# A sequence-mixing layer with a feed-forward layer: pipelining over blocks, norms applied in PSUM, rows moved by TensorE

## The edit

The program of each block is cut in two. The half `gh` 0 of block b+1's products and norms, its value, its coefficient rows and their running products are done during block b's operands; the half `gh` 1 is done beside block b's own recursion. W_bc no longer lies in SBUF whole: a ring of four tiles is loaded from memory in every block. Products go through two PSUM banks of 512 columns, 8 units per half, instead of two slots of 1024 columns. The reciprocal norms stay f32 and are spread by f32 matmuls from a selection matrix, without the split in bf16 parts; DVE multiplies them in PSUM and works on from there. The rows of `ub` and of the chunk inputs `kin` are moved between partitions by matmuls with the identity and then copied by ACT in whole, instead of by 32-row copies. Outputs are split in a local part and a part from the states; the mask of the scores is one operation per half instead of four. POOL loses the product with S for E and one with S for the c operand, and adds contiguous tiles.

```diff
-        w_bc = sb("w_bc", [P, 2, NQ * NH * NS])
+        w_ring = sb("w_ring", [P, 4, 2 * 4 * P])
...
+            def weights(b, gh):
+                for q in range(4):
+                    k = 4 * gh + q
+                    if not isinstance(b, int) or 16 * b + 2 * k > 6:
+                        sp.wait_ge(w_mm, 16 * b + 2 * k - 6)
+                    sp.dma_start(w_ring[:, q, :], a["w_bc"][k]).then_inc(w_slot[q], 16)
...
+            def products(b, gh):
+                def sums(u):
+                    q = u // 2
+                    pe.wait_ge(sq_ready, 16 * b + 8 * gh + u + 1)
+                    for i in range(2):
+                        g4 = 2 * (u % 2) + i
+                        mm = pe.matmul(ps[32 * q:32 * q + 32, 4, 0:TB], band[:, 28 - 4 * g4:60 - 4 * g4],
+                                       sq[:, u % 2, TB * i:TB * i + TB], start=(g4 == 0), stop=(g4 == 3))
+                    mm.then_inc(nrm_mm, 1)
+                pe.wait_ge(v_ready, 2 * b + 2)
+                for u in range(8):
+                    q = u // 2
+                    if u % 2 == 0:
+                        pe.wait_ge(w_slot[q], 32 * b + 16 * gh + 16)
+                    if u >= 2:
+                        pe.wait_ge(raw_ready, 16 * b + 8 * gh + u - 1)
+                    weights = w_ring[:, q].rearrange("p (h c) -> p h c", h=2)
+                    for i in range(2):
+                        g4 = 2 * (u % 2) + i
+                        for half in range(2):
+                            mm = pe.matmul(ps[:, 6 + u % 2, TB * i:TB * i + TB], weights[:, half, P * g4:P * g4 + P],
+                                           V[:, half, :], start=(half == 0), stop=(half == 1))
+                    mm.then_inc(w_mm, 1)
+                    if u:
+                        sums(u - 1)
+                sums(7)
...
+            def scale(b, k):
+                gh, q = k // 4, OPERAND[k % 4]
+                if k == 0:
+                    pe.wait_ge(coef_used, 10 * b + 10)
+                    pe.wait_ge(rt_step, 4 * b + 2)
+                elif k == 1:
+                    pe.wait_ge(ub_ready, 4 * b + 4)
+                    pe.wait_ge(dtv_used, b + 1)
                 else:
...
-            def scale(b, k):
-                q, gh = ORDER[k]
-                if k in (0, 4):
-                    pe.wait_ge(rt3_ready, 8 * b + k + 4)
-                    pe.wait_ge(rt_step, RT * b + (7 if k == 0 else RT))
-                if k == 0:
-                    pe.wait_ge(dtv_used, b + 1)
-                if k in (2, 3):
-                    pe.wait_ge(raw_ready, 8 * b + 5 + k)
-                if AFTER[k]:
-                    pe.wait_ge(normed, 8 * b + AFTER[k])
+                    pe.wait_ge(ec, EC * b + FREE[k])
+                if k == 4:
+                    pe.wait_ge(rt_step, 4 * b + 4)
+                rows = slice(32 * q, 32 * q + 32)
                 for g4 in range(4):
-                    rows = P * (4 * (q % 2) + g4)
-                    mm = pe.matmul(slot(SLOT[k])[:, TB * g4:TB * g4 + TB], sel3[:, rows:rows + P],
-                                   rt3[:, 2 * gh + q // 2, :],
+                    mm = pe.matmul(slot(k % 2)[:, TB * g4:TB * g4 + TB], pick[rows, P * g4:P * g4 + P], rt[rows, gh, :],
                                    start=True, stop=True)
                 mm.then_inc(r_mm, 1)
...
+            def own_values(b):
+                pe.wait_ge(vt_ready, b + 1)
+                for gh in range(2):
+                    for r in range(4):
+                        for j in range(4):
+                            g4 = (j + r) % 4
+                            col = CH * DH * (4 * gh + g4)
+                            mm = pe.matmul(ps[32 * j:32 * j + 32, 2, col:col + CH * DH],
+                                           ident[:, 32 * g4:32 * g4 + 32], VT[:, gh, :, DH * j:DH * j + DH],
+                                           start=True, stop=True)
+                mm.then_inc(ub_mm, 1)
...
+                pe.wait_ge(kraw_ready, 2 * b + gh + 1)
+                by_group = ps[:, 6, :].rearrange("p (a g d) -> p a g d", g=4, d=DH)
+                for r in range(4):
+                    for j in range(4):
+                        g4 = (j + r) % 4
+                        mm = pe.matmul(by_group[32 * j:32 * j + 32, :, g4, :], ident[:, 32 * g4:32 * g4 + 32],
+                                       kraw[:, :, DH * j:DH * j + DH], start=True, stop=True)
+                mm.then_inc(kin_mm, 1)
...
+            def first_half(b, before):
+                dt_rows(b)
+                if before:
+                    chunk_inputs(b - 1, 1)
+                    scores(b - 1, 1)
+                    outputs_local(b - 1)
+                else:
+                    pe.wait_ge(raw_ready, 16 * b + 8)
+                dt_inner(b)
+                products(b, 1)
+                own_values(b)
+                scale(b, 0)
+                scale(b, 1)
+                if before:
+                    outputs_state(b - 1, {4: lambda: scale(b, 2), 7: lambda: scale(b, 3)})
+                else:
+                    scale(b, 2)
+                    scale(b, 3)
+            def second_half(b, before, after):
+                gate(b)
+                if before:
+                    projection(b - 1)
+                if after:
+                    value(b + 1)
+                    d_rows(b + 1)
+                scale(b, 4)
+                chunk_inputs(b, 0)
+                scale(b, 5)
+                scores(b, 0, {4: lambda: scale(b, 6)})
+                scale(b, 7)
+                if after:
+                    pe.wait_ge(gm_ready, 2 * b + 1)
+                    products(b + 1, 0)
...
-                dve.reciprocal(rt[rows, :], rt[rows, :]).then_inc(rt_step, 1)
-                dve.wait_ge(rt_step, n + 2)
-                n += 2
-                dve.tensor_copy(rt_hi[rows], rt[rows, :]).then_inc(rt_step, 1)
-                dve.wait_ge(rt_step, n + 1)
-                dve.tensor_tensor(rt[rows, :], rt[rows, :], rt_hi[rows], ALU.subtract).then_inc(rt_step, 1)
-                dve.wait_ge(rt_step, n + 2)
-                dve.tensor_copy(rt_mid[rows], rt[rows, :]).then_inc(rt_step, 1)
-                dve.wait_ge(rt_step, n + 3)
-                for q in (2 * part, 2 * part + 1):
-                    qr = slice(NH * q, NH * q + NH)
-                    dve.tensor_tensor(rt3[2 * NH:3 * NH, q, :], rt[qr, :], rt_mid[qr], ALU.subtract).then_inc(rt_step, 1)
-            def normed_slots(b, k0, k1):
-                for k in range(k0, k1):
-                    q, gh = ORDER[k]
-                    dve.wait_ge(r_mm, 8 * b + k + 1)
-                    dve.tensor_tensor(raw[:, q, gh], raw[:, q, gh], slot(SLOT[k]), ALU.mult).then_inc(normed, 1)
...
+                dve.reciprocal(rt[:, part, :], rt[:, part, :]).then_inc(rt_step, 1)
+            def operands(b, gh, after_e=lambda: None, after_t=lambda: None, after_scale=lambda: None):
+                n, r = EC * b + EH * gh, 8 * b + 4 * gh
+                A, B = over_time(slot(0)), over_time(slot(1))
+                def step(out, x, y):
+                    dve.tensor_tensor(out, x, y, ALU.mult).then_inc(ec, 1)
+                dve.wait_ge(r_mm, r + 1)
+                step(slot(0), raw[:, 0, gh], slot(0))
+                dve.wait_ge(ec, n + 1)
+                step(A, A, steps(pd, gh, 0))
+                dve.wait_ge(ec, n + 2)
...
+                step(over_time(E[:, 1, gh]), A, steps(S[:, 0], gh, 0))
+                step(over_time(E[:, 0, gh]), A, steps(S[:, 1], gh, 0))
+                after_e()
+                dve.wait_ge(r_mm, r + 2)
+                step(slot(1), raw[:, 1, gh], slot(1))
+                dve.wait_ge(ec, n + 5)
                 if gh == 1:
...
+                    dve.wait_ge(ec_pool, EP * b + 2)
+                step(over_time(T0), B, steps(Z[:, 0], gh, 1))
+                step(over_time(T1), B, steps(Z[:, 1], gh, 1))
+                after_t()
+                dve.wait_ge(r_mm, r + 3)
+                step(slot(0), raw[:, 3, gh], slot(0))
+                dve.wait_ge(ec, n + 8)
+                step(over_time(raw[:, 3, gh]), A, steps(S[:, 0], gh, 1))
+                dve.wait_ge(r_mm, r + 4)
+                step(slot(1), raw[:, 2, gh], slot(1))
+                dve.wait_ge(ec, n + 10)
+                step(over_time(raw[:, 2, gh]), A, steps(S[:, 1], gh, 1))
+                after_scale()
+                step(B, B, steps(pi, gh, 1))
+                dve.wait_ge(ec, n + 12)
+                dve.wait_ge(y_mm, 8 * b)
+                step(over_time(C[:, 0, gh]), B, steps(Z[:, 0], gh, 1))
+                step(over_time(C[:, 1, gh]), B, steps(Z[:, 1], gh, 1))
...
+            def block_steps(b, before, after):
+                def between_blocks():
+                    if before:
+                        gated(b - 1)
+                def scores_in():
+                    mask_scores(b, 0)
+                hooks = {2: lambda b: row_scales(b, 0), 13: turn_values}
+                if before:
```

(140 more changed lines are left out.)

479 lines of the change are left out of this document (174 added, 305 removed).

## The program it belongs to

```python
def attn(x, W_in, dw_weight, dw_bias, W_bc, W_out, skip, A_log, dt_bias):   # x is layer-normed
    proj = x @ W_in.T                                   # gate 256, value 256, params 64
    value = silu(dw_bias + causal_conv4(value_raw, dw_weight))
    dt = clip(softplus(params[..., 0] + dt_bias), 1e-4, 0.1)
    kd = 0.5 * sigmoid(params[..., 1]);  A = exp(A_log)
    bc = (value @ W_bc.T).reshape(Bsz, Tlen, H, 4, N)   # 4096 outputs per token
    bc = bc / (sqrt(sum(bc * bc, axis=-1, keepdims=True)) + 1e-8)
    Bz, Bx, Cz, Cx = bc[..., 0, :], bc[..., 1, :], bc[..., 2, :], bc[..., 3, :]
    def step(z, s):                                     # for every t
        S = 1 / (1 + dt * kd + dt * dt * A)
        z = S * (z - dt * A * s + dt * Bz * u)
        s = s + dt * z + dt * Bx * u
        y = sum_n(Cz * z) + sum_n(Cx * s)
    return ((y + skip * value) * silu(gate)) @ W_out.T
x = x + attn(layernorm(x), ...)
x = x + ffn(layernorm(x), ...)                          # 128 -> 512 -> 128, gelu, low-rank terms
```

## Where the time went without the edit

| what (profiled execution) | value |
|---|---|
| time of this execution, and its span | 1208.41 us, 1206.5 us |
| busy: PE, DVE, ACT, POOL | 794.7 us (66%), 941.4 us (78%), 537.9 us (45%), 444.1 us (37%) |
| mean granted TensorE clock | 0.772 of full speed |
| DVE recursion, L953 and L957, 512 operations each | 149.5 and 147.5 us |
| DVE splits of the reciprocals, L978, L980, L982, L986 | 5.4, 6.7, 4.6, 13.4 us |
| DVE products with recursion results, L1000, six forms | 100.0, 51.9, 39.9, 21.4, 19.6, 19.6 us (144 operations) |
| DVE idle before L920 and before L925 | 24.4 us (until ACT L659), 40.2 us (until ACT L663) |
| ACT copies of squares and products, L693 and L694 | 65.5 and 65.2 us, 64 operations each |
| PE scores, L479 | 139.1 us, 8192 instructions |

### Its profile

How to read it: one execution, slowest core, us unless ns; L and a number is a source line. 1 busy time by engine, 2 the same in 40 slices (tenths; PEclk the granted TensorE clock), 3 DMA queues, 4 the chain that set the end, 5 groups by cost and what they waited for, 6 DMA issues and landing times.

```text
span 1206.5 us, 37203 instructions
## 1 busy us (share of the span) xinstructions
PE 794.7 (66%) x15792; PEld 617.3 (51%) x15792; DVE 941.4 (78%) x1879; ACT 537.9 (45%) x1005; POOL 444.1 (37%) x517
## 2 busy tenths in 40 slices
PE   2429553896359773895459783796449773695488
PEld 2326443665357553664347562564347563563366
DVE  5668797959796797949797697958887697958851
ACT  2246334563525434554535534454435534364043
POOL 2000651335250560426350570516441560516540
PEclk9769775996569875797659875897659975797579
DMA  6100000000000000000000000000000000000001
GB/s 228 58 1 1 7 2 3 3 0 14 2 4 1 12 4 3 2 1 14 2 4 1 1 15 2 3 1 14 2 4 2 1 13 3 3 1 25 3 4 36
DMA packets 10179, 15.05 MB, mean 12 GB/s; under 512 B 2080, under 2 KB 8368, under 8 KB 9616
## 3 DMA queue, kind: packets, MB, share of 16 engines
q1 hardware_dynamic: 10000, 12.45, 3.2%
HBM read 9.77 MB, written 2.49 MB: 10 GB/s over the span
## 4 chain that ended last, share of the span: by engine, by line
PE 34%; DVE 30%; issue 17%; ACT 9%; POOL 8%; DMA 1%; DVEq 0%; POOLq 0%; SPq 0%; ACTq 0%
PE ps L420 18%; PE ps L433 9%; DVE C L1000 5%; DVE pi L911 3%; DVE raw L1000 3%; ACT pd L659 3%; DVE raw L993 3%; ACT pi L663 3%; DVE E L1024 2%; POOL st_all L834 2%; DVE raw L901 2%; ACT vb L748 2%; POOL st_all L829 2%; POOL raw L809 2%; DVE pi L927 2%
## 5 line engine op out<-in xcount | busy, mean ns | idle before, releaser
L420 PE MATMUL ps<-V,w_bc 128*128 128x256 f32 x1024 | 235.2, 384 | 23.5 <-DVE AB L931 23.5
L479 PE MATMUL ps<-C,raw 32*32 32x32 f32 x8192 | 139.1, 235 | 130.1 <-issue 68.5
L420 PEld LDWEIGHTS ps<-V,w_bc 128*128 128x128 f32 x1024 | 191.1, 191 | 59.1 <-issue 34.1
L479 PEld LDWEIGHTS ps<-C,raw 32*32 32x32 f32 x8192 | 128.9, 138 | 145.3 <-issue 144.8
L803 POOL TENSOR_TENSOR E<-raw,ZS 128x1024 f32<-128x1024 f32 x16 | 54.2, 3385 | 366.6 <-DVE raw L1000 366.6
L953 DVE TENSOR_TENSOR rec_t<-AB,ZS 128x128 f32<-128x128 f32 x512 | 149.5, 331 | 0.7
L957 DVE TENSOR_TENSOR ZS<-ZS,rec_t 128x128 f32<-128x128 f32 x512 | 147.5, 327 | 0.6
L748 ACT ACTIVATE vb<-raw 32x128 f32<-32x128 f32 x256 | 78.6, 307 | 150.1 <-POOL raw L837 96.2
L693 ACT ACTIVATE C<-ps 128x1024 f32<-128x1024 f32 x64 | 65.5, 1024 | 148.2 <-PE ps L420 148.0
L993 DVE TENSOR_TENSOR raw<-raw,ps 128x1024 f32<-128x1024 f32 x64 | 76.4, 1214 | 69.8 <-PE ps L406 69.7
L497 PE MATMUL ps<-ub,E 128*32 128x32 f32 x2048 | 33.9, 242 | 136.7 <-DVE raw L1052 68.7
(11 more groups left out here) (158 smaller groups left out, 1670.2 us busy)
## 6 DMA issues: line engine op xcount, KB each, us to landing
w_bc<-in_w_bc SPq DMA_DIRECT2D x2, 2048.0 KB, 10.6
x_scratch<-raw SPq DMA_DIRECT2D x1, 1024.0 KB, 3.9
xt<-in_x SPq DMA_DIRECT2D x8, 128.0 KB, 4.0
out_y<-C SPq DMA_DIRECT2D x4, 256.0 KB, 2.3
x<-x_scratch SPq DMA_DIRECT2D x7, 128.0 KB, 2.9
coef<-in_sel SPq DMA_DIRECT2D x1, 512.0 KB, 5.1
w_conv<-in_conv_w SPq DMA_DIRECT2D x1, 512.0 KB, 4.5
w_bc<-in_w SPq DMA_DIRECT2D x2, 256.0 KB, 2.7
```

Source lines behind the costliest of these rows:

```text
L420: mm = pe.matmul(slot(k % 2)[:, TB * g4:TB * g4 + TB], w_bc[:, half, col:col + P], V[:, half, :], start=(half == 0), stop=(half == 1))
L479: mm = pe.matmul(ps[rows, 4 + bank, L * m:L * m + L], EF[comp][rows, gc, :], C_rows[rows, comp, gc // CH, gc % CH, :], start=(comp == 0), ...
```

## Forecast, written ahead of the run

VectorE and the waits in its serial order were taken as the bound. Per block 14 + 23 - 25 = 12 us gained, some 90 us over eight, a bit less in first and last: 1120 us, range 1045 to 1185.

## On the chip

The kernel now needs 11.3% more time.

The changed kernel took 1350.01 us (median of 4 runs, 1342.02 to 1354.41) against 1211.31 us for the kernel before on the same chip; the ratio is 1.1133, with a 95% interval of 1.107 to 1.1196. One block lasts 156.9 us, from the first product of one block's operands to the next one's (587.83 to 744.73 us), where it lasted 137.3 us.

What follows compares the result with a forecast made beforehand.

Steps and rivals of the forecast that it cites:

- VectorE's saved work: VectorE, per block: row moves 3.5 us and splits 3.8 us go, operand products take 34 us instead of 41; 14 us saved.
- Most of that is off the path, or already in these waits: TensorE's growth of some 20 us a block, from spreading matmuls and row moves, was given no further cost.
- the sum: Per block: 14 us of work saved plus 23 us of old waits, less 25 us of new waits, 12 us gained.
- For the coefficients' step rows: Step rows stand behind the next block's first products, 22 us of TensorE; VectorE has 11 us to do, waits 11 us.
- For the gated outputs: New VectorE wait at the gated outputs, 3 us a block.
- After the second reciprocals: New VectorE wait for the scale after the second reciprocals, 2 to 3 us a block.
- For the mask of the scores: The mask waits for scores, which stand behind chunk inputs and their moves: about 8 us a block.
- The price of a spreading group: Spreading on TensorE: one bf16 instruction becomes two f32, 5.8 us a block to 15 us (64 at 0.23 us).
- The rival named: TensorE becomes the bound at low clock, delaying products, scores, scales 15 us a block; about 1300 us, chance of slower 0.11.
- the 125 us that the prediction amounts to: Length of one block after the change: 137.3 us before, less the 12 us a block forecast as gained.

## Afterwards

### Why the prediction was wrong

The prediction said faster, 1120 us; the kernel was slower, 1350 us.

**The main cause.** After the change VectorE waits for TensorE, which works its queue in order: its waits grew by 35 us in each block. The largest piece of what was added to that queue are the f32 matmuls that spread the norms over the state rows. They took 46.7 us of TensorE as bf16 and 180.6 us as f32. With that alone put to bf16 (and the rest of the change kept), the kernel took 1264.8 us instead of 1350.0: 85 of the 139 us lost. The second piece is the order. With the step rows (two selections that VectorE's coefficients begin with) moved from behind the next block's half of the products to its middle, the kernel took 1291.7 us, 58 us less; with both edits 1233.9 us, 116 of the 139 us. A third edit, the residual and the skip product earlier in VectorE's order, brought it to 1192.9 us, below the 1211 us of the kernel before. TensorE is not full after the change, though (119.9 of the 156.9 us of a block): what binds is the order in which the two engines hand over to each other.

**VectorE's saved work: right.** The prediction took 14 us a block from VectorE (row moves, splits, fewer and plainer operand products). In the block read, one from the middle of each trace, it was busy 111.5 us before and 96.95 us after: 14.5 us. The three pieces named measured 14.7 us (3.5, 3.8 and 7.4), and a product in PSUM took 1222 ns, as 1.21 us was assumed. That the whole agrees too is in part luck: the skip product cost 3.0 us a block more than before (last section), and the recursion 1.7 us less.

**"Most of that is off the path, or already in these waits": the step that failed.** The prediction saw TensorE grow by some 20 us a block and put it at nothing in the sum. It grew by 25.7 us in the block read (94.2 to 119.9). VectorE's waits went not from 23 to 25 us a block, as the sum had it, but from 24.0 to 59.0, by then all of them for TensorE. That is the whole loss of a block: 137.3 - 14.5 + 35.0 = 157.8, and it took 156.9 us.

The blocks are not all of it. Between the two profiled executions lie 146 us. From VectorE's coefficients of the first block to those of the last it took 1050.8 us instead of 941.1, 110 of them; before that, these first coefficients began at 98.0 us instead of 66.6, after a wait of 30.7 us for TensorE, which now has the first half of the first block's products ahead of their step rows. The sum had no term for this start. With bf16 spreading and earlier step rows the stretch from first to last was down to 936.2 us, below that of the kernel before, and the first coefficients still began at 96.4: the 23 us by which that execution was longer than the one of the kernel before come from the start.

**Each wait against what was foreseen.**

- For the coefficients' step rows: 11 us foreseen, 25.6 measured. The products and their sums took 26.5 us, not 22, in part since their first two units ran at the lower clock (6.26 us for 16 instructions, 1.99 us for 8 later on). A spreading group of 3.8 us stood ahead of them, and 7.5 us of idle time and rows behind them.
- For the first spread norms of a block: nothing foreseen, 9.9 us measured. From the chunk inputs and scores of the block before over the second half of the products to these norms TensorE takes longer than VectorE's recursion. TensorE itself stood idle for 6.4 us in there, because VectorE masked those scores only at 713.9 us, 5 us after they were done.
- For the gated outputs: 3 us foreseen, 9.4 measured. Two spreading groups of 3.78 us each are put inside the outputs.
- After the second reciprocals: 2 to 3 us foreseen, 7.7 measured. The next block's value waits for the skip product, and the coefficient rows for the value, and they stand ahead of the norms on TensorE. With the residual and the skip product earlier this wait was 3.9 us, but the next one, for the scores, grew from 6.5 to 9.6, and the kernel gained 20 us.
- For the mask of the scores: 8 us foreseen, 6.5 measured.

**The price of a spreading group.** The prediction took 64 instructions at 0.23 us, 15 us a block, 9 more than in bf16; they took 180.6 / 8 = 22.6, 17 more. A group of eight f32 instructions took 1.99 us at the clock of 1.00 and 3.78 at 0.50, and four of the eight groups of a block ran at the lower clock. In bf16, the four instructions of a group took 0.60 and 1.03 us. So bf16 to f32 cost 3.3 and 3.7 times as much, not the two that the count of instructions suggests. The Trainium skill, FP8 and Floating Point Precision, section TensorE Precision Notes, has f32 as four passes through the array; the traces agree roughly, with 3.3 to 3.7.

**The rival named was the one that came, but for its clock.** It said that TensorE could become the bound at a low clock and push every product, score and scale later, 15 us a block more; it was 19.6 us a block. Its 1300 us was 50 short, and 20 of these are its own sum (15 us over eight blocks on 1211 make 1330). The mean clock fell from 0.772 to 0.751 only, so a lower clock of the whole is not what brought it. The chance of 0.11 looks low in hindsight. By busy time alone there was room, 94 us of TensorE in a block of 137, but 20 us more of it stand in one order with the things that VectorE waits for.

**In the kernel before** the same growth cost less. With each bf16 spreading matmul issued four times there, the spreading took 104 us more, TensorE's busy time rose by 79 us and the kernel took 39 us more, 49% of that; with the f32 spreading of the changed kernel put to bf16, 122 us of TensorE gave back 85, 70%.

**Still open.** With bf16 spreading and earlier step rows a block still took 139.9 us, against the 125 us that the prediction amounts to. VectorE waited 47.6 us of it, 23 for scores. Nearly half of what the earlier step rows gained is the recursion running faster, not a shorter wait. The start was not tried either: there the step rows stand behind all of the first products in every version. Nor was an earlier mask for the scores of the block before. The part that the row moves on TensorE have in it (24.3 us for the chunk inputs and 13.3 us for the values over the span) was not tried by itself, nor was what the lower clock costs as such.

### What to carry to other kernels

When an engine at 78% is relieved by giving work to one at 66%, write the receiver's queue down in order for one period, with every hand-over, before summing what the first one saves: here VectorE's 14.5 us were real and TensorE's queue took them back more than twice. Price a matmul by its type and by the clock of the stretch in which it will stand; a group of four small f32 selection matmuls between two dependent vector operations cost 1.99 to 3.78 us where its bf16 form cost 0.60 to 1.03. And put the few short rows that the other engine waits for in the middle of the long independent batch in an in-order queue, not behind it. Do not take a shorter wait for time gained: with the step rows early, 12.6 of the 21.5 us that their wait lost in a block came back as the wait for the scores. And count the start apart from the blocks: what a pipeline does ahead for the next block, it has to do before the first one too.

### What the runs showed of the hardware

**A vector operation with a scalar waited for GpSimd.** The skip product (one tile from SBUF and a scalar per partition) took 431 ns before the change and 1917 ns after it, with the same code. The timeline of the kernel after:

```profile
616.54 2.35 POOL L868 TENSOR_TENSOR C<-C,raw 128x1024 f32<-128x1024 f32 x1 [16.66 <-DVE C L1030]
617.51 0.41 DVE L1101 TENSOR_TENSOR xn_pad<-ps,xt 128x256 f32 x1
617.85 3.64 DVE L1085 TENSOR_SCALAR YG<-V,skip 128x256 f32<-128x256 f32 x2
...
618.84 2.40 POOL L870 TENSOR_TENSOR C<-C,raw 128x1024 f32<-128x1024 f32 x1
621.34 0.27 DVE L1020 TENSOR_SCALAR rt<-rt 128x256 f32<-128x256 f32 x1
```

The first of the two ends 0.2 us after GpSimd's first sum (618.9) and the second 0.3 us after its second (621.2), while a VectorE operation that reads PSUM and SBUF (L1101) kept its 0.41 us beside the same sum. With the residual and the skip product moved ahead of GpSimd's sums, and nothing else changed, it was fast again:

```profile
598.53 0.41 DVE L1101 TENSOR_TENSOR xn_pad<-ps,xt 128x256 f32 x1
598.86 0.70 DVE L1085 TENSOR_SCALAR YG<-V,skip 128x256 f32<-128x256 f32 x2
```

The Trainium skill, SBUF — State Buffer, section SBUF: two separate sides, tells of a port pair that VectorE in some modes and GpSimd take as an exclusive lock for a whole instruction; these rows agree with it.

The wait did not vanish with the move. Of the 23.9 us that the skip product lost over the span (29.5 to 5.6), 10.2 came back at the next operation with a scalar, the one on the roots (L1020, 5.3 to 15.5 us, 330 to 969 ns each), which now came beside GpSimd's sums.

**The recursion's small operations were slower beside GpSimd.** These multiplications with both inputs in SBUF (L1001, 128x128) in two stretches of the changed kernel, with their busy time and number:

```profile
694.00:714.00 20.00, 7.76 (x20) 0.50 0.02 4
714.00:741.00 27.00, 10.52 (x44) 0.88 0.20 62
```

They took 388 ns each in the first stretch, where GpSimd was busy 17.1 of 20 us, and 239 ns in the second, where it was busy 3.3 of 27. In the kernel before it was 373 and 241 ns. So when GpSimd's work falls into a time in which VectorE waits anyway, VectorE's busy time falls by itself; so read, that is the 27 us of the recursion with the step rows early.

**TensorE stood at the lower clock where it had short matmuls and waits.** It was granted 0.50 from 688 to 714 us, where TensorE was busy 13.4 of 26 us with short matmuls and waits, and 1.00 from 661 to 681 us, where it was busy 18.6 of 20 with the products. From 642 to 651 us it was busy 7.9 of 9 us, mostly with the 32x32 matmuls of the scores, and still stood at 0.50. The mean (0.751, and 0.772 before) hardly shows any of this. The Trainium skill, TensorE: Matmul & The Clock Gate, section What's actually happening, has the lower clock as the default that activity releases; the long batch at 1.00 and the short pieces at 0.50 agree.

**The end of TensorE's loop showed as 4.2 to 4.3 us of idle time.** No release ends it in the profile (4.28 us before the step rows in the changed kernel, 4.24 us before the chunk inputs where these come first), and 1.9 to 2.1 us follow a few instructions later. That it is the loop's turn is read from its place, not shown. With the step rows ahead of it, VectorE was busy through it (9.8 of the 10 us from 622 to 632 us). But the chunk inputs and scores still come behind it, so these 6 us stand in the queue ahead of the scores that VectorE then waited 17.7 us for.
